# Both silus of the input sections by ScalarE's Silu function alone, two back to back between the decays

### What is the reference?

```python
xn = _layernorm(x, ln_gamma, ln_beta)
proj = xn @ W_in + b_in
u, res = jnp.split(proj, 2, axis=-1)
u = sum((up[:, i:i + seq, :] * conv_w[i] for i in range(k))) + conv_b
u = jax.nn.silu(u)
x_dbl = u @ W_x
dt, Bm, Cm = jnp.split(x_dbl, [DT_RANK, DT_RANK + N_STATE], axis=-1)
delta = jax.nn.softplus(dt @ W_dt + b_dt)
A = -jnp.exp(A_log)
# selective scan over t: h = exp(delta_t * A) * h + (delta_t * u_t) * B_t;  y_t = h . C_t;  y += u * D
y = _selective_scan(u, delta, A, Bm, Cm, D)
y = y * jax.nn.silu(res)
return y @ W_out + b_out + x
```

### What does the change do?

ScalarE applies Silu to the res bank and to the convolution's bank in one step, one after the other, once both are full, and writes the results itself. VectorE's two products per channel group are gone, and ScalarE's counter, not VectorE's, tells that the banks are empty. The silus are no longer doubled, so the factors 0.5 and 0.25 and the 4x identity go too.

```diff
-FILLS = {"in": "AD" + "AD" + "ADD" * G + "A" + "A" * G,
+FILLS = {"in": "AD" + "AD" + "AAA" * G + "A" + "A" * G,
...
-            if 36 <= i < 84 and (i - 36) % 3 < 2:
-                j, kind = divmod(i - 36, 3)
-                f = f0 + PAIRS + 3 * j + 1 + kind
-                act.wait_ge(s_fill, f + 1)
-                k = 2 * (G * s + j) + kind
+            if 37 <= i < 85 and (i - 37) % 3 == 0:
+                j = (i - 37) // 3
+                f = f0 + PAIRS + 3 * j + 1
+                k = G * s + j
+                act.wait_ge(s_fill, f + 2)
                 if k >= 2:
-                    act.wait_ge(s_evD, EMPTIED_N[f - 3] if j >= 1 else EMPTIED_N[f0 + SUMS + 3])
-                act.activation(r_th[kind], ps_w[f % 2][:], AF.Tanh, scale=0.5).then_inc(s_th, 1)
+                    act.wait_ge(s_srst[j % 2], 16 * (k // 2))
+                act.activation(r_sr[j % 2], ps_w[f % 2][:], AF.Silu).then_inc(s_evA, 1)
+                act.activation(r1[:, j * SEC:(j + 1) * SEC], ps_w[(f + 1) % 2][:], AF.Silu).then_inc(s_evA, 1)
...
-            if 37 <= i < 85 and (i - 37) % 3 < 2:
-                j, kind = divmod(i - 37, 3)
-                f = f0 + PAIRS + 3 * j + 1 + kind
-                dve.wait_ge(s_th, 2 * (G * s + j) + kind + 1)
-                k = G * s + j
-                if kind == 0:
-                    if k >= 2:
-                        dve.wait_ge(s_srst[j % 2], 16 * (k // 2))
-                    dst = r_sr[j % 2]
-                else:
-                    dst = r1[:, j * SEC:(j + 1) * SEC]
-                dve.scalar_tensor_tensor(dst, r_th[kind], 1.0, ps_w[f % 2][:], op0=OP.add, op1=OP.mult
-                                         ).then_inc(s_evD, 1)
```

More of the change, by code:

```diff
@@ L154, in build_program @@
     c_eye = sb("c_eye", [128, 128], BF16)
-    c_eye4 = sb("c_eye4", [128, 128], BF16)
     c_sel = sb("c_sel", [96, 32], BF16)
@@ L211, in build_program @@
     r_uraw = [b_s[:, i * 512:(i + 1) * 512] for i in range(2)]
-    r_th = [b_s[:, 1024 + i * 1024:2048 + i * 1024].bitcast(F32) for i in range(2)]
     r_sr = [b_s[:, 3072 + i * 512:3584 + i * 512] for i in range(2)]
@@ L274, in build_program @@
     s_xn = sem("s_xn")
-    s_th = sem("s_th")
     s_srst = [sem(f"s_srst{i}") for i in range(2)]
@@ L395, in inp @@
                 j = (i - 38) // 3
-                sp.wait_ge(s_evD, EMPTIED_N[F0[p] + PAIRS + 3 * j + 1])
+                sp.wait_ge(s_evA, EMPTIED_N[F0[p] + PAIRS + 3 * j + 1])
                 sp.dma_start(out=g_hbm[c][j, :, 3, t0:t0 + SEC], in_=r_sr[j % 2]).then_inc(s_srst[j % 2], 16)
@@ L399, in inp @@
                 j = (i - 48) // 12
-                sp.wait_ge(s_evD, EMPTIED_N[F0[p] + PAIRS + 3 * (4 * j + 3) + 2])
+                sp.wait_ge(s_evA, EMPTIED_N[F0[p] + PAIRS + 3 * (4 * j + 3) + 2])
                 sp.dma_start(out=g_hbm[c][4 * j:4 * j + 4, :, 2, t0:t0 + SEC].rearrange("g p t -> p g t"),
@@ L670, in inp @@
                         act.wait_ge(s_ost[k], 16 * 4 * out_before(p))
-                act.activation(b_B, ps_w[f % 2][64:80, :], AF.Identity, scale=0.5)
-                act.activation(b_C, ps_w[f % 2][96:112, :], AF.Identity, scale=0.5).then_inc(s_xd, 1)
-                act.activation(b_dt, ps_w[f % 2][0:64, :], AF.Identity, scale=0.5).then_inc(s_evA, 1)
+                act.activation(b_B, ps_w[f % 2][64:80, :], AF.Identity)
+                act.activation(b_C, ps_w[f % 2][96:112, :], AF.Identity).then_inc(s_xd, 1)
+                act.activation(b_dt, ps_w[f % 2][0:64, :], AF.Identity).then_inc(s_evA, 1)
             if 88 <= i < 106:
@@ L691, in inp @@
                     act.wait_ge(s_fill, f + 1)
-                    if k == 0:
-                        act.wait_ge(s_evD, EMPTIED_N[f0 + PAIRS + 3 * G - 1])
                     act.activation(r_sp[k % 3], ps_w[f % 2][:], AF.Relu, scale=-1.0, bias=c_44b[:, k:k + 1]
@@ L841, in dve_program @@
         dve.tensor_copy(c_rows[0:32, :], p_rows[0:32, :]).then_inc(s_pd, 1)
-        dve.wait_ge(s_cast, 16 * N_CAST)
-        dve.tensor_scalar(c_eye4[:], c_eye[:], 4.0, None, op0=OP.mult).then_inc(s_cset, 1)
         def quant_bias(b, first):
@@ L941, in mod @@
                 dve.tensor_tensor(c_gabo[:], c_gaq[:], p_bout[:], OP.mult)
-                dve.tensor_scalar(c_gaq[:], c_gaq[:], 0.25, None, op0=OP.mult)
                 gate(c_gb, 5 * FT, PD1 + 7)
@@ L1128, in inp @@
                         pe.wait_ge(s_cast, 16 * N_CAST)
-                        pe.wait_ge(s_cset, 2)
+                        pe.wait_ge(s_pd, 7)
                     pe.wait_ge(s_xn, 4 * s + 4)
@@ L1161, in inp @@
                     bank = open_bank(f)
-                    pe.wait_ge(s_evD, EMPTIED_N[f - 1])
+                    pe.wait_ge(s_evA, EMPTIED_N[f - 1])
                 for k in range((i - 84) * 8, (i - 84) * 8 + 8):
@@ L1202, in outp @@
                     bank = open_bank(f)
-                    pe.matmul(bank[:], c_eye4[:], b_t2[:, m * SEC:(m + 1) * SEC], start=True, stop=False)
+                    pe.matmul(bank[:], c_eye[:], b_t2[:, m * SEC:(m + 1) * SEC], start=True, stop=False)
                 for k in range(half * 8, half * 8 + 8):
```

### What did one profiled run look like?

How to read it: one execution, slowest core, us unless ns; L and a number is a source line. 1 busy time by engine, 2 the same in 40 slices (tenths; PEclk the granted TensorE clock), 3 DMA queues, 4 the chain that set the end, 5 groups by cost and what they waited for, 6 DMA issues and landing times.

```text
span 4258.4 us, 54585 instructions; the slowest of 8 cores (4228.4 to 4258.4 us)
## 1 busy us (share of the span) xinstructions
PE 2798.9 (66%) x11561; PEld 1075.2 (25%) x11792; DVE 3601.0 (85%) x3636; ACT 2492.6 (59%) x3348; POOL 2648.2 (62%) x2354
## 2 busy tenths in 40 slices
PE   3727557326547347557757588775659777796969
PEld 1202113002113113122322133332213333242424
DVE  1159888859999899989999899999999999999931
ACT  3366776746776665746566564656666464655632
POOL 1036665646676676767776687777668777565610
PEclk8958669558769558678878798887879888897989
DMA  9555446564434643373423445542344526353545
GB/s 178 148 166 157 137 136 195 143 136 133 128 120 156 152 125 119 126 237 109 155 83 112 146 134 183 179 152 84 116 148 134 183 89 194 109 160 126 164 135 159
DMA packets 245315, 611.53 MB, mean 144 GB/s; under 512 B 23904, under 2 KB 122688, under 8 KB 236672
## 3 DMA queue, kind: packets, MB, share of 16 engines
q1 hardware_dynamic: 238464, 579.40, 43.4%
q0 software_dynamic: 6528, 28.62, 4.5%
HBM read 499.96 MB, written 140.77 MB: 150 GB/s over the span
## 4 chain that ended last, share of the span: by engine, by line
PE 29%; issue 23%; DVE 18%; ACT 15%; DMA 8%; SPq 3%; POOL 2%; DVEq 1%; ACTq 0%; another core or an unknown queue 0%; POOLq 0%
DVE b_h L1060 10%; PE ps_w L1231 9%; ACT ps_dA L780 6%; PE ps_w L1245 5%; DVE r_bt L1024 4%; PE ps_w L1205 4%; PE ps_w L1145 3%; PE ps_y L1274 3%; PE ps_w L1139 3%; DMA r_w<-wout_bf 3%; POOL r_tmp L1330 2%; ACT b_s L687 1%; ACT b_u L683 1%; ACT b_s L662 1%; DMA r_w<-wmod 1%
## 5 line engine op out<-in xcount | busy, mean ns | idle before, releaser
L1330 POOL TENSOR_TENSOR r_tmp<-b_h,b_C 128x1024 bf16<-128x1024 f32 (+1 forms) x1280 | 2226.5, 1739 | 961.5 <-DVE r_bt L1024 889.9
L1060 DVE TENSOR_TENSOR_SCAN b_h<-ps_dA,st_h,r_bt 128x1024 f32<-128x1024 f32 (+1 forms) x1280 | 2450.7, 1915 | 115.3 <-ACT ps_dA L780 94.2
L780 ACT ACTIVATE ps_dA<-r_g,c_A 128x1024 f32<-128x1024 bf16 (+1 forms) x1280 | 1206.8, 944 | 783.3 <-DVE b_h L1060 772.5
L1274 PE MATMUL ps_y<-r_tmp,c_eye 128*128 128x512 bf16 x1987 | 778.9, 460 | 843.3 <-POOL r_tmp L1330 690.4
L1024 DVE TENSOR_TENSOR r_bt<-r_g,b_B 128x1024 bf16<-128x1024 bf16 (+1 forms) x1280 | 749.5, 586 | 12.0 <-DMA b_B<-bc_hbm 11.7
L1326 POOL COPY st_h<-b_h 128x1 f32<-128x1 f32 x1024 | 397.9, 389 | 407.5 <-DMA b_C<-bc_hbm 196.6
L1274 PEld LDWEIGHTS ps_y<-r_tmp,c_eye 128*128 128x128 bf16 x2048 | 181.2, 101 | 1293.7 <-issue 1189.3
L1231 PE MATMUL ps_w<-b_t,r_w 128*128 128x512 bf16 x2007 | 482.9, 388 | 21.3 <-ACT b_t L733 18.8
L1245 PE MATMUL ps_w<-b_u,r_w 128*128 128x512 bf16 x2009 | 473.1, 382 | 2.8 <-DMA r_w<-w2q_bf 0.8
L1139 PE MATMUL ps_w<-b_u,r_w 128*128 128x512 bf16 x882 | 227.0, 401 | 80.5 <-DVE b_s L903 73.4
L1231 PEld LDWEIGHTS ps_w<-b_t,r_w 128*128 128x128 bf16 x2048 | 203.3, 100 | 273.8 <-issue 44.4
(11 more groups left out here) (158 smaller groups left out, 2580.4 us busy)
## 6 DMA issues: line engine op xcount, KB each, us to landing
r_w<-w2q_bf SPq DMA_DIRECT2D x144, 512.0 KB, 4.2
r_w<-win_bf SPq DMA_DIRECT2D x112, 640.0 KB, 4.6
r_w<-w1q_bf SPq DMA_DIRECT2D x128, 512.0 KB, 3.9
r_g<-g_hbm SPq DMA_DIRECT2D x48, 1024.0 KB, 6.3
g_hbm<-b_u SPq DMA_DIRECT2D x128, 256.0 KB, 2.4
r_w<-wout_bf SPq DMA_DIRECT2D x64, 512.0 KB, 4.6
b_u<-xs SPq DMA_DIRECT2D x32, 512.0 KB, 8.0
g_hbm<-b_s SPq DMA_DIRECT2D x128, 128.0 KB, 3.8
```

What stands on the lines that cost most here:

```text
L780: act.activation(ps_dA[u % 2][:, 0:t], r_g[j % 2][:, 0:t], AF.Exp, scale=c_A[:, g * NS + n:g * NS + n + 1]).then_inc(s_dA, 1)
L1060: dve.tensor_tensor_scan(r_h[u % 3][:, 0:t], ps_dA[u % 2][:, 0:t], r_bt[u % 3][:, 0:t], st_h[:, col:col + 1], op0=OP.mult, op1=OP.add).the ...
L1274: mm = pe.matmul(ps_y[:, hh * 512:(hh + 1) * 512], c_eye[:], r_tmp[v % 4][:, hh * 512:(hh + 1) * 512], start=(n == 0), stop=False)
L1330: pool.tensor_tensor(r_tmp[v % 4][:, 0:t], r_h[v % 3][:, 0:t], b_C16[:, o:o + t], OP.mult).then_inc(s_tmp, 1)
```

### How fast was the old version?

| what | value |
|---|---|
| time before, median of 2 runs | 4323.91 us (4255.99 and 4391.83) |
| profiled execution | 4260.08 us |
| its span, slowest core | 4258.4 us |
| spans of the 8 cores | 4228.4 to 4258.4 us |
| VectorE busy | 3601.0 us, 85% |
| TensorE busy (products) | 2798.9 us, 66% |
| GpSimd busy | 2648.2 us, 62% |
| ScalarE busy | 2492.6 us, 59% |
| chain that ended last | PE 29%, issue 23%, DVE 18%, ACT 15%, DMA 8% |

### What was predicted before the run?

The prediction took VectorE as the limit in the 112 channel groups beside the scan before the change. It added +88 us for 80 groups and +38 us for 32, +126 us on 4258.4 us: about 4385 us, range 4290 to 4500 us.

### Faster or slower?

The kernel now needs 3.3% more time.

The changed kernel takes 1.033 times the time of the kernel before (95% interval 1.0271 to 1.039): slower. Its time is 4380.5 us, the median of eight runs at 4376.2 to 4430.0 us.

A forecast was written before the change was run, and what follows sets the result against it.

The forecast's parts named there:

- Silu in another table than Exp: Channel groups of in(1) to in(7): each Silu pair costs two loads, 2.57 us per group, some 267 us of ScalarE.
- The rival: Silu shares Exp's table, no loads come, nearly all of VectorE's 152 us is gained: about 4130 us; faster by over 2%: 0.09.
- VectorE's 152 us: Two products of 0.677 us leave VectorE per channel group, 1.35 us, or 152 us over 112 groups.
- VectorE's relief can't be used: Channel groups beside the scan: ScalarE's work per group rises from 4.1 to 6.7 us, near the old 7.30 us cycle.
- Worse is the bank: Channel groups: both banks are held until the convolution is full and the table loaded; 8.4 us per group, 1.1 us more.
- 8.4 us a group beside the long chunks: Group time there: TensorE's 5.9 us, load and first silu 1.9 us, about 0.6 us for a decay in front.
- 1.1 us more than 7.30, +88 us for 80 groups: Groups beside the long chunks: each takes 1.1 us more than the present 7.30 us, +88 us over 80 groups.
- +1.2 us for each of the 32 groups in in(1) and in(2), +38 us: In in(1) and in(2), where TensorE is less full, each of 32 groups takes 1.2 us more, +38 us.

### Why was the prediction right, and where its steps were off?

The prediction was 4385 us, slower by over 2%, range 4290 to 4500; measured were 4380.5 us and a ratio of 1.033. The main cause is shown: with Tanh written in place of Silu, and so without the table loads but with the same instructions otherwise, the changed kernel took 4175 us, 205 us less and 2.4% below the kernel before. The change lost because Silu's table is not Exp's, and one or both of the two reloads of 1.283 us that a channel group needs stand in the chain that ends last (seen in the trace for 71 of 75 groups). The direction and the main cause were foreseen. That the sum came within 5 us is luck, as two of its steps were off in opposite directions.

A lap below is the time from one channel group's res Silu to the next group's, on core 1, and the u products are TensorE's eight products that make u of the next group in the bank that the res Silu empties. The stretches are the seven of the trace in which the 112 channel groups of the input sections 1 to 7, in(1) to in(7), run beside the scan, the first two beside its short chunk and the other five beside the long ones; together they went from 931 to 1070 us.

- **Silu in another table than Exp, about 208 loads more, 267 us more of ScalarE.** Right: 210 more loads, 113 at the Silu and 112 at the decays, and ScalarE busy 2759.1 us instead of 2492.6. The Trainium skill, "ScalarE: Activation LUTs", section "Table sets: the hidden batching unit", says that tables come in sets, that tanh is in exp's set, and advises to batch calls by set; the trace agrees, with no load at the decays where the function between them is Tanh, and two around each Silu pair. Its section "What ACT_TABLE_LOAD costs" puts a switch at about 2.66 us, a load and a drain. Here the trace differs: a load takes 1.283 us, and ScalarE was on its next work at 2319.08 after a load begun at 2317.78, 1.30 us in all, right behind the activation that ended at 2317.76. The measurement decides.
- **The rival: Silu shares Exp's table, about 4130 us.** Its condition fell with the loads. Its price was near: without loads the changed form took 4175 us, and with the res bank emptied one step ahead of the convolution's, also without loads, 4108 us. There VectorE's 152 us come in whole: core 1's span falls from 4248.8 to 4096.9 us.
- **VectorE's relief can't be used.** It holds as far as tested. The kernel before with one Silu in place of a Tanh, so with 214 loads and both products still on VectorE, took 4364 us against 4380.5 for the change that takes them off. The changed kernel also empties the banks together, and no run takes that apart from the relief. VectorE was busy 67% of the stretches, from 91%.
- **"Worse is the bank": the res bank is held until the convolution is full and the table loaded.** The link exists, but the ranking was off. Holding the bank alone, without loads, costs 67 us (4175 against 4108 us); the loads cost 205 us. They act in part through that same bank: on core 1 the u products waited 221.9 us for it with loads and 86.9 us without. And with loads the joined form is the better one: with the two Silus in two steps the loads rise by 180 more and the kernel takes 4479 us.
- **8.4 us a group beside the long chunks: TensorE's 5.9 us, a load and the first silu, 1.9 us, and 0.6 us for a decay in front.** The path was right for most groups, and the decay was the wrong term. In 49 of the 75 laps of in(3) to in(7) the Silu's load began only when the convolution was full. Where nothing else held it, such a lap took 7.59 us at full clock: 5.56 us from the start of the u products to the load, and 2.03 us from there to the next u products. No decay stood in front: ScalarE was idle for 1.01 us there. In 22 of the other 26 laps the chain closed over ScalarE and held both loads: res Silu 0.60, u products 1.89, copy of u 0.95, load 1.28, two decays 2.15, load 1.28, 8.34 us with the gaps. The mean over laps at full clock is 8.10 us, 0.3 us less than predicted.
- **1.1 us more than 7.30, +88 us for 80 groups.** The sum came out, +92 us measured for the five stretches (19 + 13 + 27 + 17 + 16), but not by the step it was made of. What fills it up is a term that the prediction left out: TensorE's granted clock fell to 1.2 GHz in 34 of 75 laps instead of 7, at 9.82 us a lap. An estimate from the counts: the full-clock part is 75 x (8.10 - 7.42) = 51 us, and the clock's 34 x (9.82 - 8.10) - 7 x (9.38 - 7.42) = 45 us, about half. The two errors, a lap too long and a clock taken as full, balanced.
- **+1.2 us for each of the 32 groups in in(1) and in(2), +38 us.** Under-sized: +26 and +21 us, 1.5 us a group. The granted clock there was 0.88 and 0.87, from 0.92 and 0.90.

Why 2.57 us of loads a group turn into a loss of 2.0 us of lap (224 us in 112 groups, from 846 us without loads to 1070 us): a lap that closes over the convolution at full clock is 7.59 us with the loads and 6.31 us without, longer by 1.28 us, one load; the laps that close over ScalarE hold both, and the clock adds its part. Against the kernel before it is only 1.2 us a group: without the loads the changed form is 85 us faster in these stretches than the kernel before, and that gain is spent first.

### What carries over to other kernels?

Before a function goes onto ScalarE between others, count the table changes that it brings and find where each load stands in program order: one load here cost about 1 us of the end (205 us for 210), three quarters of its 1.283 us, though ScalarE was only 60% busy before, since of each pair one, and in 22 of 75 laps both, stood in the chain that ends last. Prefer a function of the table that is already loaded, even at the price of arithmetic on another engine; and when the relieved engine gains nothing, look in the timeline for the lap that repeats, and not at busy shares.

A small edit tells the two apart: the new code with a function of the loaded table shows what the new structure is worth (here a gain of 2.4%, and 4.0% with the banks emptied one by one), and the old code with the new function what the loads cost.

### What did the runs show of the hardware?

Loads in ScalarE's stream slowed TensorE's products too: where TensorE stood still 1.3 to 3.5 us ahead of each group's u products, its granted clock was at 1.2 GHz within 34 of 75 laps (one channel group to the next), and eight products that take 1.89 us at 2.4 GHz took up to 3.48 us. With Tanh in place of Silu, so by the same code without the loads, it was 4 of 75, and the other seven cores show the same: 32 to 37 laps with the loads, 2 to 5 without.
